# The output gate of a gated delta-rule attention kernel as three fp32r products instead of one fp32 product

## The chip, the cores and the metric

One Trainium2 chip, all 8 cores. Each core works on 2 of the 16 sequences, with the same weights. The metric is the device time of the slowest core, in microseconds.

## The reference

For 16 sequences of 256 tokens with 256 features, x + attention(layernorm(x)) + ffn(layernorm(x)). The part that the change touches is the output gate `g2`:

```python
q, k, v = short_conv(xn @ Wq), short_conv(xn @ Wk), short_conv(xn @ Wv)   # 16 heads of 128
g = exp(-softplus(xn @ Wfa @ Wfb + dt_bias) * exp(A_log))                 # decay
for t in range(T):                                                        # delta rule, per head
    S = S * g[t]; S = S + k[t] * ((v[t] - k[t] @ S) * beta[t]); o[t] = q[t] @ S
g2 = xn @ Wga @ Wgb                                                       # output gate, 128 per head
o = o * rsqrt(mean(o * o) + EPS) * norm_w * sigmoid(g2)
y = x + o @ Wo + ffn(xn)                                                  # ffn with ternary weights
```

`xn @ Wga` is one 128-column matrix for all heads; each head multiplies it by its own 128x128 block of `Wgb`.

## The kernel before

A core holds 512 tokens (2 sequences, 4 chunks of 128). The recurrence is done by a chunked form: within chunks a tree of levels (1, 2, 4, ... 128 tokens) builds the matrices of key and query products, a triangular inverse is built up by doubling (2, 4, ... 64), and then the output follows. The 16 heads go through a software pipeline written out by hand: in step `a` every engine works on the levels of head a, the inverse and the output of head b = a-1, the projections and convolutions of head c = a+1, the last scaling of head d = a-2, and the splitting of the weights of head e = a+2. The order on each engine is the order of the calls in its `step`; semaphores tie the engines together (`now` waits for a step of this head, `before` for that of the head before, `older` for two heads before). Step 0 also carries the ffn, step 15 and what is behind it the products with Wo (`head_out`, L686), which fill the gaps of PE there.

The projections are fp32 products done as three fp32r products (`three`, L356 to L358): high weight by high data, high weight by low data, low weight by high data. ACT makes the high part of a head's 128x896 weights by a rounding copy (`split`, L912), POOL the low part by a subtraction (`split`, L1472). The output gate is different: `gate2` (L526) is one fp32 product of `wgb` (the head's block of Wgb, 128x128, loaded by `load_wgb`, L326) and `gaT` (xn @ Wga transposed, 128x512, made once by ACT at L1037 in `first_head`). It writes the bank bG. In a step PE runs, at the doubling h = 16, inv_m (L448), level (L422), inv_t (L464, with L466 at h = 32), then `gate2`, and at h = 32 again inv_m. inv_m at h = 32 waits for `t16_ok`, the addition of DVE at L1165 for h = 16 (`inv_t`). ACT reads the gate at L900 (tanh).

Behind step 15 there is a drain: PE runs gate2 of head 15, inv_m for h = 2 (L448), then `out_norms` of head 14 (L532), which waits for POOL's sum of squares (`out_squares`, L1445), which waits for ACT's squares (`out_sq`, L906), which wait for the output product of head 14 (L514 to L516).

Of the kernel before, what the change touches and what calls it, by code (L numbers as in the profile page):

```python
# [7 lines left out]
F32 = mybir.dt.float32  # L8
F32R = mybir.dt.float32r
# [5 lines left out]
P = 128  # L15
# [73 lines left out]
def build(nc, x_d, wh_d, wgb_d, sm_d, wfg_d, wb_d, wo_d, nw_d, wup_d, wgt_d, wdn_d, const_d, out_d):  # L89

    ctx = ExitStack()
    with ctx:
        def sb(name, shape, dt=F32):

            return ctx.enter_context(nc.sbuf_tensor(name, shape, dt))
# [28 lines left out]
        xl = sb("xl", [P, KT, TOK], F32R)  # L124
        fh = sb("fh", [P, TOK], F32R)
        fl = sb("fl", [P, TOK], F32R)
        gaT = sb("gaT", [P, TOK])
        beta = sb("beta", [P, HEADS, NC])


# [6 lines left out]
        def free_slots(h0, n):  # L137
# [13 lines left out]
        whi = [sb(f"whi{p}", [P, WCOLS], F32R) for p in range(2)]  # L151
        wlo = [sb(f"wlo{p}", [P, WCOLS], F32R) for p in range(2)]
        wgb = sb("wgb", [P, P])
        sm = sb("sm", [P, 16])
        gbuf = sb("gbuf", [P, TOK])
        grel = sb("grel", [P, TOK])
# [49 lines left out]
            "ACT": ["tap_k", "tap_q", "tap_v", "g_read", "g_exp", "g_ln", "g_ready", "silu_k", "silu_q", "silu_v",  # L206
                    "ksq_ok", "v_norm", "q64_ok", "aq_ok", "ax_ok",
                    "m2_ok", "m4_ok", "m8_ok", "m16_ok", "m32_ok", "m64_ok", "t64_ok", "u0_ok", "u1_ok", "osq_ok", "sg_ok",
                    "wh_hi"],
            "DVE": [f"cv{j}_{n}" for j in (1, 2, 3) for n in "kqv"]  # L210
                   + ["ssk_ok", "rec_ok", "b2_ok", "kq1", "kq2", "kq4", "kq8",
                      "kq16", "kq32", "kq64", "kq128", "ev0", "ev1", "ev2", "ev4", "ev8", "ev16", "ev32",
                      "k64_ok", "t1_ok", "t2_ok", "t4_ok", "t8_ok", "t16_ok", "t32_ok", "s1_ok", "s2_ok", "s4_ok", "s8_ok", "s16_ok", "s32_ok", "r_ok", "og_raw", "st_ok",
                      "og_ok"],
            "POOL": ["wh_lo", "sm_ok", "g_sum", "os_ok", "kl2", "kl4", "kl8", "kl16", "kl32", "kl64", "kl128", "nh_ok",
                     "mb0", "mb1", "mb2", "wo_ok", "rr_ok"],
        }

# [6 lines left out]
        PER_CORE = {  # L225
            "PE": ["xT_mm", "f_mm", "ga_mm", "beta_mm", "down_mm", "heads_mm"],
            "ACT": ["xT_ok", "xh_ok", "fh_ok", "ga_ok", "beta_exp"],
            "DVE": ["bn_ok", "mv_ok", "xn_ok", "beta_1", "beta_ok", "xl_ok", "fl_ok", "res_ok", "out_ok"],
            "POOL": ["rstd_e", "rstd_ok"],
        }  # L230

# [32 lines left out]
        def before(eng, u, *names):  # L264

            for n in names:
                if u.n > 0:
                    eng.wait_ge(S[n], value(n, u.n - 1))
# [47 lines left out]
        @block.sync  # L316
        def _(sp):
            def load_w(u):

                before(sp, u, "wh_lo")  # L320
                sp.dma_start(wraw[:, :], wh_d[u.h]).then_inc(S["w_in"], 16)

            def load_wgb(u):

                before(sp, u, "gg_mm")
                sp.dma_start(wgb[:, :], wgb_d[u.h]).then_inc(S["wgb_in"], 16)  # L326

            sp.dma_start(xt[:, :, :], x_d).then_inc(S["x_in"], 16)
            for dst, src in ((cst[:, :], const_d), (smalls[:, :, :], sm_d)):
                sp.dma_start(dst, src).then_inc(S["const_in"], 16)  # L330
            for dst, src in ((wfg[:, :, :, :], wfg_d), (wb[:, :, :], wb_d)):
                sp.dma_start(dst, src).then_inc(S["gates_in"], 16)
            load_w(Unit(0))
            for dst, src, name in ((wup_in, wup_d, "up_in"), (wgt_in, wgt_d, "gate_in"), (wdn_in, wdn_d, "down_in")):
                sp.dma_start(dst, src).then_inc(S[name], 16)
            for dst, src in ((wo[:, :, :], wo_d), (nw[:, :], nw_d)):
                sp.dma_start(dst, src).then_inc(S["wout_in"], 16)
            load_w(Unit(1))
            for h in range(HEADS):
                if h + 2 < HEADS:  # L340
                    load_w(Unit(h + 2))
                load_wgb(Unit(h))

            for i in range(2):
                sp.wait_ge(S["out_ok"], i + 1)
                sp.dma_start(out_d[:, 2 * i:2 * i + 2, :], xt[:, 2 * i:2 * i + 2, :]).then_inc(S["out_done"], 16)
            sp.wait_ge(S["out_done"], 32)

        @block.tensor
        def _(pe):  # L350
# [167 lines left out]

            def gate2(u, c):

                pe.wait_ge(S["wgb_in"], u.dma)
                if c:
                    now(pe, c, "g_read")
                else:
                    now(pe, u, "v_norm")
                mm(bG[:, :], wgb[:, :], gaT[:, :], start=True, stop=True).then_inc(S["gg_mm"], 1)  # L526

            def out_norms(u):

# [233 lines left out]
        def _(act):  # L763
# [138 lines left out]
            def out_sq(u):  # L902
# [2 lines left out]
                before(act, u, "st_mm")  # L905
                A(osq[:, :], bS[:, :], ACT.Square).then_inc(S["osq_ok"], 1)  # L906

            def split(u, p):

                act.wait_ge(S["w_in"], u.dma)  # L910
                older(act, u, "proj_v", "wh_lo")
                A(whi[p][:, :], wraw[:, :], ACT.Copy).then_inc(S["wh_hi"], 1)  # L912

            def step(a, b, c, d, e, p):
# [12 lines left out]
                if c and a.h > 0:  # L927
                    gate_exp(c)
                    gate_ln(c)
                if e:  # L930
                    split(e, p)
                spare(a.h, 4)
# [93 lines left out]
            def first_head(gu, first):  # L1026

                tap(first, "k")
                gate_parts(first)
                tap(first, "q")  # L1030
                now(act, gu, "beta_mm")
                A(beta[:, :, :].rearrange("p h c -> p c h"), bB[:, 0:HEADS * NC].rearrange("p (c h) -> p c h", c=NC),
                  ACT.Exp, scale=-1.0).then_inc(S["beta_exp"], 1)
                gate_exp(first)
                gate_ln(first)
                now(act, gu, "ga_mm")
                A(gaT[:, :], bM[:, :], ACT.Copy).then_inc(S["ga_ok"], 1)  # L1037
                gate_out(first)
                silu_tables()
                silu(first, "k")  # L1040
                tap(first, "v")
                silu(first, "q")
                split(Unit(1), 1)
                expert(0)
                key_copies(first)
                expert(1)
                expert(2)
                expert(3)
# [7 lines left out]
            first_parts(gu)  # L1056
            first_head(gu, first)
            b, d = pipeline(step)
            gate2(b)
            for h in LEVELS[1:]:  # L1060
                inv_m(b, h)
# [8 lines left out]
        def _(ve):  # L1070
# [267 lines left out]
            def low_gates(gu):  # L1338

                now(ve, gu, "fh_ok")  # L1340
                TT2(fl[:, :], bG[:, :], fh[:, :].bitcast(F32), ALU.subtract).then_inc(S["fl_ok"], 1)

            def betas(gu):

                now(ve, gu, "beta_exp")
                TS(beta[:, :, :], beta[:, :, :], 1.0, None, ALU.add).then_inc(S["beta_1"], 1)
                now(ve, gu, "beta_1")
                nc.vector.reciprocal(beta[:, :, :], beta[:, :, :]).then_inc(S["beta_ok"], 1)
                now(ve, gu, "beta_ok")

            def first_head(gu, u):
# [10 lines left out]
                first(u)  # L1362
                expert(1)
                betas(gu)
                norms(u, 0)
                for j in (1, 2, 3):
                    conv(u, "v", j)
# [39 lines left out]
        def _(gp):  # L1407
# [54 lines left out]
            def scales(u):  # L1462
# [2 lines left out]
                before(gp, u, "rb_mm")  # L1465
                GT(rr[:, :], st[:, :], const(K_NHALF, NC), ALU.pow).then_inc(S["rr_ok"], 1)

            def split(u, p):

                now(gp, u, "wh_hi")  # L1470
                older(gp, u, "proj_v")
                GT(wlo[p][:, :], wraw[:, :], whi[p][:, :].bitcast(F32), ALU.subtract).then_inc(S["wh_lo"], 1)  # L1472

            def step(a, b, c, d, e, p):
# [8 lines left out]
                spare(a.h, 2)  # L1483
                up(a, 4)
                scaled_masks(a, 2)
                spare(a.h, 4)
                up(a, 8)
                if c and a.h > 0:
# [56 lines left out]
            for k in expert_turn(0, 0):  # L1545
                expert(k)
            b, d = pipeline(step)
            scales(d)
            out_squares(b, 1)
            scales(b)  # L1550
# [49 lines left out]
```

## Time and profile before

| | us |
|---|---|
| median of 3 runs | 557.29 (556.2 to 558.2) |
| the profiled execution, device time | 557.39 |
| its span, slowest core (core 7) | 555.5 |
| spans of the 8 cores | 550.8 to 555.5 |
| PE busy, of the span of core 7 | 503.3 |
| DVE busy | 394.5 |
| ACT busy | 338.3 |
| POOL busy | 321.9 |

The sum of the prediction is made against the profiled execution; its device time is 1.9 above its span. PE's busy time is that of matmul records, whose ends are modelled. An fp32 matmul on 128 rows leaves two records (x2), an fp32r matmul one. The granted TensorE clock is given as a share of 2.4 GHz: 1.00 is 2.4, 0.50 is 1.2.

### The profile page before, as it was taken

The page shows a single profiled execution, that of the slowest core. Times are in us where ns is not written, and L with a number is a line of the kernel's source. Part 1 is how long each engine was busy: PE and PEld are TensorE (multiplying, and loading weights), DVE is VectorE, ACT ScalarE, POOL GpSimd, SP SyncE. Part 2 cuts the span into 40 slices and gives each one's busy share as a digit, 9 for nine tenths or more (in the row PEclk, how much of TensorE's full clock was granted, in tenths as well). Part 3 has the DMA queues.
Part 4 walks back from the last instruction along what each step waited for, and adds up shares of the span by engine and source line. Part 5 has one row for each costly group of instructions (what it writes and reads, how often), then busy time and mean ns, then how long its engine had stood idle before and what let it go on. Part 6 is the DMA issues. An engine that isn't in the chain of part 4 may idle for free.

```text
span 555.5 us, 17454 instructions; the slowest of 8 cores (550.8 to 555.5 us)
## 1 busy us (share of the span) xinstructions
PE 503.3 (91%) x6738; PEld 396.5 (71%) x6738; DVE 394.5 (71%) x901; ACT 338.3 (61%) x701; POOL 321.9 (58%) x438
## 2 busy tenths in 40 slices
PE   1866688999999999999999999999999999999996
PEld 1555577777777777777777777777777777777774
DVE  5996776878787878787878787878787878642212
ACT  2464474776767676767676767676767676415120
POOL 2056594757575757575757575757575756541101
PEclk9978798999999999999999999999999999999997
DMA  8810001010101010101010101010101000000001
GB/s 232 301 39 1 1 2 34 8 35 7 35 8 36 8 34 7 36 7 35 6 36 7 35 7 35 7 34 8 36 6 36 7 2 8 1 2 6 1 2 39
DMA packets 6417, 16.51 MB, mean 30 GB/s; under 512 B 960, under 2 KB 3136, under 8 KB 5824
## 3 DMA queue, kind: packets, MB, share of 16 engines
q1 hardware_dynamic: 6336, 15.39, 9.1%
q8 instruction: 55, 0.90, 0.7%
q14 instruction: 26, 0.21, 0.1%
HBM read 14.86 MB, written 0.52 MB: 28 GB/s over the span
## 4 chain that ended last, share of the span: by engine, by line
PE 72%; issue 12%; DVE 10%; ACT 2%; DMA 2%; POOL 2%; SPq 0%; POOLq 0%; DVEq 0%; ACTq 0%
PE bank L422 10%; PE bank L464 8%; PE bank L448 7%; PE bank L356 6%; PE bank L358 4%; PE bank L357 4%; PE bank L439 3%; PE bank L686 3%; PE bank L526 3%; PE bank L539 3%; DMA slots<-wup_dram 2%; PE bank L466 2%; PE bank L514 2%; PE bank L431 2%; PE bank L474 2%
## 5 line engine op out<-in xcount | busy, mean ns | idle before, releaser
L1427 POOL TENSOR_TENSOR G<-G 128x256 f32<-128x256 f32 (+2 forms) x96 | 71.2, 742 | 84.7 <-PE bank L422 62.5
L1081 DVE SCALAR_TENSOR_TENSOR acc<-bank,sm,acc 128x510 f32<-128x510 f32 x144 | 106.5, 740 | 6.3 <-ACT acc L779 5.0
L1118 DVE TENSOR_TENSOR KQ<-KQ,G 128x512 f32<-128x512 f32 (+1 forms) x112 | 75.8, 677 | 28.9 <-PE bank L431 20.5
L1435 POOL TENSOR_TENSOR KL<-KL,G 128x256 f32<-128x256 f32 x96 | 70.0, 729 | 5.0 <-PE bank L431 5.0
L841 ACT ACTIVATE M<-bank 128x256 f32<-128x256 f32 x80 | 30.3, 379 | 68.6 <-PE bank L448 68.5
L1445 POOL TENSOR_TENSOR osq<-osq,qsq 128x512 f32<-128x512 f32 x16 | 20.4, 1277 | 85.9 <-ACT osq L906 85.9
L448 PEld LDWEIGHTS bank<-Tm,L 64*64 64x64 f32 x1280 | 44.3, 134 | 33.3 <-issue 33.1
L422 PE MATMUL bank<-KQ,KL 128*64 128x64 f32 x1280 | 55.3, 229 | 8.8 <-DVE AQc L1124 6.0
L779 ACT ACTIVATE acc<-bank,sm 128x512 f32<-128x512 f32 x48 | 33.0, 687 | 44.0 <-issue 38.9
L464 PE MATMUL bank<-M,Tt 64*64 64x64 f32 x1152 | 59.7, 224 | 0.0
L422 PEld LDWEIGHTS bank<-KQ,KL 128*64 128x64 f32 x1280 | 44.6, 138 | 20.8 <-issue 16.7
L448 PE MATMUL bank<-Tm,L 64*64 64x64 f32 x1280 | 54.5, 223 | 2.5 <-DVE Tm L1165 0.3
L464 PEld LDWEIGHTS bank<-M,Tt 64*64 64x64 f32 x1152 | 47.1, 134 | 8.4 <-issue 3.7
L1165 DVE TENSOR_TENSOR Tm<-bank,Tm 128x128 f32<-128x128 f32 (+1 forms) x80 | 22.9, 287 | 38.1 <-PE bank L464 28.2
L356 PE MATMUL bank<-xh,whi 128*128 128x512 f32 x96 | 47.8, 498 | 1.7 <-DVE xl L1336 0.8
L1458 POOL TENSOR_TENSOR mb<-cst,b2n 128x128 f32<-128x128 f32 x96 | 38.2, 417 | 3.9 <-DVE b2n L1105 3.7
L357 PE MATMUL bank<-xl,whi 128*128 128x512 f32 x96 | 38.3, 399 | 0.0
L358 PE MATMUL bank<-xh,wlo 128*128 128x512 f32 x96 | 38.1, 397 | 0.0
L1472 POOL TENSOR_TENSOR wlo<-wraw,whi 128x896 fp32r<-128x896 f32 x16 | 33.7, 2107 | 7.2 <-ACT whi L912 7.2
L686 PE MATMUL bank<-wo,OG 128*128 128x256 f32 x128 | 36.7, 413 | 0.8 <-DVE OG L1196 0.8
L1087 DVE TENSOR_TENSOR KQ<-kq,G 128x1024 f32<-128x1024 f32 x16 | 19.9, 1246 | 18.5 <-PE bank L439 18.5
L1134 DVE TENSOR_TENSOR L<-bank,mb 128x128 f32<-128x128 f32 x96 | 25.4, 265 | 9.2 <-POOL mb L1458 8.3
(154 smaller groups left out, 1208.8 us busy)
## 6 DMA issues: line engine op xcount, KB each, us to landing
wraw<-wh_dram SPq DMA_DIRECT2D x16, 448.0 KB, 3.4
wo<-wo_dram SPq DMA_DIRECT2D x1, 2048.0 KB, 20.4
slots<-wup_dram SPq DMA_DIRECT2D x1, 1024.0 KB, 11.0
slots<-wgt_dram SPq DMA_DIRECT2D x1, 1024.0 KB, 13.5
slots<-wdn_dram SPq DMA_DIRECT2D x1, 1024.0 KB, 15.8
wgb<-wgb_dram SPq DMA_DIRECT2D x16, 64.0 KB, 2.7
xt<-x_dram SPq DMA_DIRECT2D x1, 512.0 KB, 4.4
out_dram<-xt SPq DMA_DIRECT2D x2, 256.0 KB, 2.0
```

Source lines behind the costliest of these rows:

```text
L356: mm(bnk[:, :], whi[p][:, cols], hi, start=first, stop=False)
L357: mm(bnk[:, :], whi[p][:, cols], lo, start=False, stop=False)
L358: return mm(bnk[:, :], wlo[p][:, cols], hi, start=False, stop=last)
L422: last = mm(bnk[rows, c * H:(c + 1) * H].rearrange("p (k n h) -> p k n h", k=2, h=h), left[:, t0:t0 + H], right, start=True, stop=True)
L448: last = mm(bM[rows, c * H:(c + 1) * H], L[p][rows, LEVELS.index(h), c, :], Tm[rows, c, :], start=True, stop=True)
L464: last = mm(bT[rows, c * H:(c + 1) * H], Tt[rows, c, :], M[rows, c, :], start=True, stop=True)
L686: last = mm(out_cols(out_bank, c), OG[:, u.h, c * P:(c + 1) * P], wo[:, u.h, :], start=(u.h == 0 and c % 2 == 0), stop=(u.h == HEADS - 1 a ...
L1081: STT(a, s, sm[:, c0 + 3 - j:c0 + 4 - j], a, ALU.mult, ALU.add).then_inc(S[f"cv{j}_{n}"], 1)
L1118: TT2(o, o, g, ALU.mult).then_inc(S[f"kq{2 * h}"], 1)
L1427: GT(G[2 * h][:, :].unsqueeze(2), g2[:, :, 0, :], g2[:, :, 1, :], ALU.mult)
L1435: GT(o, s, g, ALU.mult).then_inc(S[f"kl{2 * h}"], 1)
L1458: last = GT(mb[:, n, :, :], const(K_SM + SB * n, SB).unsqueeze(1).to_broadcast([P, NC, SB]), b2n[:, :].unsqueeze(2).to_broadcast([P, NC, S ...
```

## The change

The gate product becomes three fp32r products of `gah`, `gal` (the high and low part of the shared 128x512 matrix, made once) and `wgh`, `wgl` (the parts of the head's block). ACT writes `gah` where it wrote `gaT`. DVE makes `gal` once, in `first_head` between `betas` and `norms`. For each head ACT rounds `wgb` into `wgh`, and POOL subtracts to get `wgl`, in the step before the product's place in PE's order; for head 15 both are behind the last step, ahead of the drain. PE waits for `wg_lo` instead of the DMA, and the next load of `wgb` waits for `wg_lo` instead of the product.

```diff
-        gaT = sb("gaT", [P, TOK])
+        gah = sb("gah", [P, TOK], F32R)
+        gal = sb("gal", [P, TOK], F32R)
...
+        wgh = sb("wgh", [P, P], F32R)
+        wgl = sb("wgl", [P, P], F32R)
...
             def load_wgb(u):
 
-                before(sp, u, "gg_mm")
+                before(sp, u, "wg_lo")
                 sp.dma_start(wgb[:, :], wgb_d[u.h]).then_inc(S["wgb_in"], 16)
...
             def gate2(u, c):
 
-                pe.wait_ge(S["wgb_in"], u.dma)
+                now(pe, u, "wg_lo")
+                if u.h == 0:
+                    now(pe, whole, "gal_ok")
                 if c:
                     now(pe, c, "g_read")
                 else:
                     now(pe, u, "v_norm")
-                mm(bG[:, :], wgb[:, :], gaT[:, :], start=True, stop=True).then_inc(S["gg_mm"], 1)
+                mm(bG[:, :], wgh[:, :], gah[:, :], start=True, stop=False)
+                mm(bG[:, :], wgh[:, :], gal[:, :], start=False, stop=False)
+                mm(bG[:, :], wgl[:, :], gah[:, :], start=False, stop=True).then_inc(S["gg_mm"], 1)
...
+            def split_gate(u):
+
+                act.wait_ge(S["wgb_in"], u.dma)
+                before(act, u, "gg_mm", "wg_lo")
+                A(wgh[:, :], wgb[:, :], ACT.Copy).then_inc(S["wg_hi"], 1)
...
                 if c and a.h > 0:
                     gate_exp(c)
                     gate_ln(c)
+                if b:
+                    split_gate(b)
                 if e:
                     split(e, p)
...
-                A(gaT[:, :], bM[:, :], ACT.Copy).then_inc(S["ga_ok"], 1)
+                A(gah[:, :], bM[:, :], ACT.Copy).then_inc(S["ga_ok"], 1)
...
             b, d = pipeline(step)
+            split_gate(b)
             gate2(b)
...
+            def low_out_gates(gu):
+
+                now(ve, gu, "ga_ok")
+                TT2(gal[:, :], bM[:, :], gah[:, :].bitcast(F32), ALU.subtract).then_inc(S["gal_ok"], 1)
...
                 betas(gu)
+                low_out_gates(gu)
                 norms(u, 0)
...
+            def split_gate(u):
+
+                now(gp, u, "wg_hi")
+                before(gp, u, "gg_mm")
+                GT(wgl[:, :], wgb[:, :], wgh[:, :].bitcast(F32), ALU.subtract).then_inc(S["wg_lo"], 1)
...
                 scaled_masks(a, 2)
+                if b:
+                    split_gate(b)
                 spare(a.h, 4)
                 up(a, 8)
...
             b, d = pipeline(step)
+            split_gate(b)
             scales(d)
             out_squares(b, 1)
```

How the instructions stand now, at three places. The first is POOL in a middle step, before and in the changed kernel (mb are the scaled masks, G and KL the products of a level, rr the last scale):

```order
L1427 TENSOR_TENSOR G<-G 128x64 [waits kq16,kl16,kl4,levels_mm]
L1435 TENSOR_TENSOR KL<-KL,G 128x64x4
L1458 TENSOR_TENSOR mb<-cst,b2n 128x128 [waits ev32,b2_ok]
L1458 TENSOR_TENSOR mb<-cst,b2n 128x128
L1427 TENSOR_TENSOR G<-G 128x32 [waits kq32,kl32,kl8,levels_mm]
L1435 TENSOR_TENSOR KL<-KL,G 128x32x8
```

```order
L1449 TENSOR_TENSOR G<-G 128x64 [waits kq16,kl16,kl4,levels_mm]
L1457 TENSOR_TENSOR KL<-KL,G 128x64x4
L1480 TENSOR_TENSOR mb<-cst,b2n 128x128 [waits ev32,b2_ok]
L1480 TENSOR_TENSOR mb<-cst,b2n 128x128
L1494 TENSOR_TENSOR wgl<-wgb,wgh 128x128 [waits gg_mm,wg_hi]
L1449 TENSOR_TENSOR G<-G 128x32 [waits kq32,kl32,kl8,levels_mm]
L1457 TENSOR_TENSOR KL<-KL,G 128x32x8
```

The subtraction `wgl` stands behind the third pair of masks and ahead of the level of 8; nothing else moved.

The second is POOL at the end of step 15 and behind it, before and in the changed kernel (the two osq rows are heads 14 and 15):

```order
L1435 TENSOR_TENSOR KL<-KL,G 128x8x32
L1435 TENSOR_TENSOR KL<-KL,G 128x2x64 [waits kl64,levels_mm]
L1445 TENSOR_TENSOR osq<-osq,qsq 128x512 [waits osq_ok]
L1466 TENSOR_TENSOR rr<-st,cst 128x4 [waits rb_mm,st_ok]
L1445 TENSOR_TENSOR osq<-osq,qsq 128x512 [waits osq_ok]
L1466 TENSOR_TENSOR rr<-st,cst 128x4 [waits rb_mm,st_ok]
```

```order
L1457 TENSOR_TENSOR KL<-KL,G 128x8x32
L1457 TENSOR_TENSOR KL<-KL,G 128x2x64 [waits kl64,levels_mm]
L1467 TENSOR_TENSOR osq<-osq,qsq 128x512 [waits osq_ok]
L1494 TENSOR_TENSOR wgl<-wgb,wgh 128x128 [waits gg_mm,wg_hi]
L1488 TENSOR_TENSOR rr<-st,cst 128x4 [waits rb_mm,st_ok]
L1467 TENSOR_TENSOR osq<-osq,qsq 128x512 [waits osq_ok]
L1488 TENSOR_TENSOR rr<-st,cst 128x4 [waits rb_mm,st_ok]
```

Here `wgl` of head 15 stands behind the sum of squares of head 14, which waits for `osq_ok`.

The third is PE at the same place, before and in the changed kernel (the first rows are the output product of head 14):

```order
L515 MATMUL bank<-AX,U 128x128
L516 MATMUL bank<-AQ,U 128x128
L526 MATMUL bank<-gaT,wgb 128x512 [waits v_norm,wgb_in]
L448 MATMUL bank<-Tm,L 64x64 [waits t1_ok,ev2,const_in]
L448 MATMUL bank<-Tm,L 64x64 x7
L532 MATMUL bank<-cst,osq 64x4 [waits og_raw,os_ok]
```

```order
L518 MATMUL bank<-AX,U 128x128
L519 MATMUL bank<-AQ,U 128x128
L531 MATMUL bank<-gah,wgh 128x512 [waits v_norm,wg_lo]
L532 MATMUL bank<-gal,wgh 128x512
L533 MATMUL bank<-gah,wgl 128x512
L451 MATMUL bank<-Tm,L 64x64 [waits t1_ok,ev2,const_in]
L451 MATMUL bank<-Tm,L 64x64 x7
L539 MATMUL bank<-cst,osq 64x4 [waits og_raw,os_ok]
```

Three products stand for one, and the first waits for `wg_lo` instead of `wgb_in`.

## Rows read from the trace of the kernel before

**Rows 1.** The page: span, busy time by engine, clock in 40 slices.

```profile
span 555.5 us, 17454 instructions; the slowest of 8 cores (550.8 to 555.5 us)
PE 503.3 (91%) x6738; PEld 396.5 (71%) x6738; DVE 394.5 (71%) x901; ACT 338.3 (61%) x701; POOL 321.9 (58%) x438
...
PEclk9978798999999999999999999999999999999997
```

**Rows 2.** Timeline of PE in step 7 (start us, us, engine, line).

```profile
270.23 0.68 PE L448 MATMUL bank<-Tm,L 64*64 64x64 f32 x16 [0.26 <-DVE Tm L1165]
...
271.45 0.68 PE L464 MATMUL bank<-M,Tt 64*64 64x64 f32 x16
272.06 1.13 PE L526 MATMUL bank<-gaT,wgb 128*128 128x512 f32 x2
273.26 0.68 PE L448 MATMUL bank<-Tm,L 64*64 64x64 f32 x16
```

**Rows 3.** Timeline of DVE in the same step.

```profile
266.33 0.29 DVE L1165 TENSOR_TENSOR Tm<-bank,Tm 128x128 f32<-128x128 f32 x1 [0.87 <-PE bank L464]
...
268.86 1.02 DVE L1118 TENSOR_TENSOR KQ<-KQ,G 128x512 f32<-128x512 f32 x1
269.80 0.28 DVE L1165 TENSOR_TENSOR Tm<-bank,Tm 128x128 f32<-128x128 f32 x1
...
272.84 0.28 DVE L1165 TENSOR_TENSOR Tm<-bank,Tm 128x128 f32<-128x128 f32 x1
```

**Rows 4.** Line L526 in the whole trace (ns min/median/max, starts).

```profile
L526 PE MATMUL bank<-gaT,wgb x32: 592/594/697, 105.4 to 513.3; 128*128 128x512 f32 x32
```

**Rows 5.** Timeline of PE in step 15, around the gate product of head 14.

```profile
497.95 1.12 PE L526 MATMUL bank<-gaT,wgb 128*128 128x512 f32 x2
498.91 1.03 PE L686 MATMUL bank<-wo,OG 128*128 128x256 f32 x4
```

**Rows 6.** Timeline of PE, a three-part product in that step.

```profile
275.56 0.50 PE L356 MATMUL bank<-xh,whi 128*128 128x512 f32 x1
...
276.45 0.68 PE L474 MATMUL bank<-Tm,LT 64*64 64x64 f32 x8
```

**Rows 7.** Groups of instructions (busy us, mean ns of one, idle).

```profile
L1458 POOL TENSOR_TENSOR mb<-cst,b2n 128x128 f32<-128x128 f32 x96 | 38.2, 417 | 3.9 <-DVE b2n L1105 3.7
...
L1472 POOL TENSOR_TENSOR wlo<-wraw,whi 128x896 fp32r<-128x896 f32 x16 | 33.7, 2107 | 7.2 <-ACT whi L912 7.2
...
L1341 DVE TENSOR_TENSOR fl<-bank,fh 128x512 fp32r<-128x512 f32 x1 | 0.7, 680 | 0.0
```

**Rows 8.** Timelines of ACT and POOL in the step of rows 2.

```profile
267.26 0.69 ACT L779 ACTIVATE acc<-bank,sm 128x512 f32<-128x512 f32 x1 [1.54 <-issue]
...
268.49 0.24 POOL L1427 TENSOR_TENSOR G<-G 128x32 f32<-128x32 f32 x1 [2.20 <-PE bank L422]
```

**Rows 9.** Timeline of PE behind the last step.

```profile
512.86 1.02 PE L526 MATMUL bank<-gaT,wgb 128*128 128x512 f32 x2
513.82 0.68 PE L448 MATMUL bank<-Tm,L 64*64 64x64 f32 x16
515.06 0.64 PE L532 MATMUL bank<-cst,osq 128*64 128x4 f32 x16 [0.56 <-POOL osq L1445]
```

**Rows 10.** Timelines of ACT and POOL behind the last step.

```profile
513.06 0.60 ACT L906 ACTIVATE osq<-bank 128x512 f32<-128x512 f32 x1 [1.69 <-PE bank L516]
...
513.74 1.27 POOL L1445 TENSOR_TENSOR osq<-osq,qsq 128x512 f32<-128x512 f32 x1 [7.45 <-ACT osq L906]
```

**Rows 11.** Timeline of PE in step 0, and the stretch behind its second row.

```profile
50.24 0.38 PE L659 MATMUL bank<-xh,wup 128*128 128x256 f32 x1 [3.06 <-DVE fu L1250]
...
84.84 1.96 PE L439 MATMUL bank<-KQ,KL 128*128 128x256 f32 x4 [2.05 <-issue]
...
84.00:90.00 6.00, 5.16 (x27) 4.84 (x28) 2.96 (x4) 2.47 (x6) 3.17 (x4) 0.72 0.23 74
```

**Rows 12.** Timeline of PE at the end of the program.

```profile
548.55 3.78 PE L686 MATMUL bank<-wo,OG 128*128 128x256 f32 x8 [0.78 <-DVE OG L1196]
```

More of the change, by code:

```diff
@@ L208, in build @@
                     "m2_ok", "m4_ok", "m8_ok", "m16_ok", "m32_ok", "m64_ok", "t64_ok", "u0_ok", "u1_ok", "osq_ok", "sg_ok",
-                    "wh_hi"],
+                    "wh_hi", "wg_hi"],
             "DVE": [f"cv{j}_{n}" for j in (1, 2, 3) for n in "kqv"]
@@ L214, in build @@
                       "og_ok"],
-            "POOL": ["wh_lo", "sm_ok", "g_sum", "os_ok", "kl2", "kl4", "kl8", "kl16", "kl32", "kl64", "kl128", "nh_ok",
+            "POOL": ["wh_lo", "wg_lo", "sm_ok", "g_sum", "os_ok", "kl2", "kl4", "kl8", "kl16", "kl32", "kl64", "kl128", "nh_ok",
                      "mb0", "mb1", "mb2", "wo_ok", "rr_ok"],
@@ L227, in build @@
             "ACT": ["xT_ok", "xh_ok", "fh_ok", "ga_ok", "beta_exp"],
-            "DVE": ["bn_ok", "mv_ok", "xn_ok", "beta_1", "beta_ok", "xl_ok", "fl_ok", "res_ok", "out_ok"],
+            "DVE": ["bn_ok", "mv_ok", "xn_ok", "beta_1", "beta_ok", "xl_ok", "fl_ok", "gal_ok", "res_ok", "out_ok"],
             "POOL": ["rstd_e", "rstd_ok"],
```

## The prediction

> **What bounds the kernel now.** I read the page first, then the timeline of one middle step on each engine, then the same at both ends of the program, and last the groups for prices. The page shows PE busy for 91% of the span and its clock at or near the full 2.4 GHz from slice 14 on [rows 1]. That alone would say that each microsecond taken from PE is a microsecond of time. The timeline of a step says otherwise at just the place of the change. PE's row of inv_m at 270.23 was released by DVE's addition L1165 with 0.26 of idle [rows 2]; that addition ran from 269.80 to 270.08 [rows 3], so a product follows the end of the addition it waits for by 0.15. Now the gate product: it starts at 272.06 and the next product, inv_m for h = 32, at 273.26, 1.20 later [rows 2]. That one waits for the addition that ran from 272.84 to 273.12 [rows 3], and 273.12 + 0.15 is 273.27. So it is DVE that sets the start behind the gate, though the row shows no idle: the modelled end of the gate product, 273.19, reaches nearly up to it. DVE in turn was released by PE at 266.33, after an idle 0.87 [rows 3], and from there to 273.12 it has 16 rows, none but the first with an idle mark. The loop of a step is therefore: PE up to the inverse product for h = 4, then DVE up to 273.12, then PE again. The gate product lies beside the DVE part. The 14 steps 1 to 14 all read alike: 1.20 from start to start, with 0.14 to 0.15 between DVE's end and PE's start.
>
> What the gate costs PE where DVE is not late is seen twice: in step 15 the next product starts 0.96 after it [rows 5], and behind the last step 0.96 as well [rows 9]. Its records are the same in kind throughout [rows 4]. So 0.24 of the 1.20 is waiting.
>
> **The product itself.** A three-part product of the same shape in a step, between 64-row products as the gate is, takes 0.89 from start to start [rows 6]. In steps 1 to 14 PE then arrives earlier at a DVE addition that has not moved: I take 0. The bounds are 0 (DVE decides) and 14 x (1.20 - 0.89) = 4.3 faster (PE decides). I take 0 because the 0.15 repeats in 14 steps, and I keep the other end for a rival. In step 15 the gain is 0.96 - 0.89 = 0.07.
>
> The Trainium skill (FP8 and Floating Point Precision, TensorE Precision Notes) says that a true FP32 product makes four passes through the array; three single passes would be three quarters of that. By that rule 0.96 becomes 0.72, and 16 gates give 3.8 instead of my 0.1, if nothing else waits.
>
> **The splits in the steps.** ACT's rounding of 128x128 is shorter than its 0.60 for 512 columns [rows 10]. It stands ahead of `split`, and the next ACT row, the tap at 267.26, has 1.54 of idle ahead of it [rows 8]: 0. If that cover were gone, taps and then DVE's convolutions would be late. POOL's subtraction stands ahead of the level of 8, whose row at 268.49 has 2.20 of idle ahead of it [rows 8]. Its price lies between 0.30 (896 columns of the same kind of subtraction take 2.11, a seventh is 0.30) and 1.27 (512 columns, [rows 10]); I take the 0.42 of a 128x128 POOL row [rows 7]. All of these fit into 2.20, so 0. The idle is in POOL's wait for PE, so KL is not later. SP's queue: the load of `wgb` goes out once POOL is done with the block, earlier than now, and has nearly a whole step to land. The loads of `wraw` behind it wait for `wh_lo`, which is later in either kernel. 0.
>
> **The start.** DVE gets one subtraction of 128x512 from a bank, 0.68 each by its twin L1341 [rows 7]. It stands in a stretch where DVE has no idle; PE waits for DVE soon after it, 3.06 ahead of the row at 50.24 [rows 11]. So I put all 0.68 on the path; the lower bound is 0, if something behind it absorbs it.
>
> **The drain behind step 15.** Now PE goes on from head 14's output to the gate of head 15 at 512.86 without a wait, then inv_m at 513.82, then `out_norms` at 515.06, which waited 0.56 for POOL's sum of squares [rows 9]. In the changed kernel the gate waits for `wg_lo` of head 15, and both splits stand behind the work that follows head 14's output. ACT: squares 513.06 to 513.66, then the rounding, under 0.60, so ready at 514.3 at the latest [rows 10]. POOL: the sum of squares 513.74 to 515.01 [rows 10], then the subtraction. PE can start at 515.01 + 0.42 + two handovers of some 0.03 = 515.5. That is 2.6 of idle where PE had none. Then 0.89 for the three products and 0.61 for inv_m (a group of sixteen 64-row records from start to start, 271.45 to 272.06 [rows 2]): `out_norms` starts at 517.0 instead of 515.06, by then without waiting. **+1.94.** Queued behind it on PE is everything left to the end, outputs and the inverse of head 15; PE is busy in nearly all of it [rows 1]. The bounds, by the price of the subtraction, are 1.8 and 2.8.
>
> **The clock.** In step 0 an idle of 3.06 stands ahead of the row at 50.24 and one of 2.05 ahead of the row at 84.84; around the second the stretch from 84 to 90 has a mean of 0.72, so (1 - 0.72) / 0.5 x 6 = 3.4 at the low level, 1.2 GHz [rows 11]. The new idle of 2.6 lies between those two, so I expect the clock to fall in the drain too, for about as long. The price: at the end eight rows of L686 take 3.78 [rows 12] against 2.06 for eight at full clock (twice the 1.03 for four, [rows 5]), a loss of 1.7 in 3.8; in 3.4 it is 1.5. The bounds are 0 (it holds) and 3.0 (twice as long). The longer idle of 2.6 over 2.05 makes me take the fall.
>
> The Trainium skill (TensorE: Matmul & The Clock Gate, HAM oscillation) says that waits between bursts of products let the gate throttle TensorE, so that the next burst begins slow. The rows of step 0 agree; none of before shows it in the drain.
>
> **The sum.** 557.39 (profiled execution; the median of the runs is 0.10 lower) + 0.68 - 0.07 + 1.94 + 1.5 = 561.44; less the 0.1, **561.3**.
>
> **The rivals.**
> 1. *The clock holds in the drain.* For it: the idle is shorter than 3.06, and PE is dense on both sides. Against it: the row of 2.05. 561.3 - 1.5 = 559.8. If the start also hides its subtraction, 559.1.
> 2. *PE decides behind the gate.* Then the whole 1.20 of a step is engine work and 14 x 0.31 = 4.3 comes back: 557.0 with the clock's fall, and 554.8 with the clock holding and the start hidden. This is the faster side. It decides once PE, not DVE's end plus 0.15, sets the start of inv_m at h = 32. For it: no idle is marked there. Against it: the 0.96 of step 15 and the constant 0.15. The rule of the passes belongs here: 0.96 to 0.72 gives 3.4 over 14 steps.
> 3. *POOL's subtraction slows the DVE part.* DVE's L1118 takes 1.02 beside a long POOL sum [rows 3] where 512 columns else take 0.68 [rows 7]. If `wgl` did that to one DVE row in each of 14 steps, 14 x 0.34 = 4.8: 566.1. Against it: at its place, around 266.3 to 266.7, DVE runs L1165 on a bank and a transpose.
>
> **How the numbers follow.** My forecast has 0.60, rival 1 0.22 (0.04 of it with the start hidden), rival 2 0.09, rival 3 0.04, and 0.05 is for a cover that hides most of the drain's wait. A difference of 0.3%, 1.7 us, is about what a measurement of this kernel can tell from no change: 559.0 and above is slower, 555.6 and below faster. Faster: the better half of rival 2, 0.05. The same: its other half, the hidden drain and a little of rival 1, 0.11. Slower: the rest, 0.84. The range, 558.9 to 563.0, takes in rival 1 and, above, the second 1.5 of clock; it leaves out rivals 2 and 3 and the hidden drain.
>
> **What would show it.** In a step: three products, then inv_m at h = 32 still 1.20 behind the first of them and 0.15 behind DVE, now with some 0.3 of idle marked; the same step length. `wgl` at about 0.42. In the drain: PE idle for 2.6 ahead of the gate of head 15, released by POOL's `wgl`, and a stretch of 1.2 GHz within some microseconds of it. I am wrong if a step gets shorter, if `wgl` costs over 1 us, or if the clock in the drain stays at 1.00.

## The result, and the profile after

The changed kernel takes 560.02 us, median of 5 runs (558.37 to 560.73), the kernel before on the same chip 556.2 (5 runs). The ratio is 1.0057, interval 1.0033 to 1.0080: slower by 3.2 us, between 1.8 and 4.5. The medians alone lie 3.8 apart, which is inside that interval. In some executions the cores of one die run at a lower clock and the time is some per cent longer; the medians below count these executions, the ratios leave them out.

The page of the changed kernel (slowest core: core 4; profiled execution 559.98):

```profile
span 558.1 us, 17549 instructions; the slowest of 8 cores (553.5 to 558.1 us)
...
PE 504.6 (90%) x6754; PEld 402.0 (72%) x6754; DVE 395.9 (71%) x902; ACT 341.6 (61%) x717; POOL 328.5 (59%) x454
...
PEclk9987798999999999999999999999999999999799
```

Two slices of the clock row differ from [rows 1] behind the start: the 38th fell to 7, and the last, a 7 before, is 9. Both are taken up below.

The middle step first, timeline of PE in step 7, which answers to [rows 2]:

```profile
270.97 0.51 PE L531 MATMUL bank<-gah,wgh 128*128 128x512 f32 x1
271.31 0.40 PE L532 MATMUL bank<-gal,wgh 128*128 128x512 f32 x1
271.55 0.40 PE L533 MATMUL bank<-gah,wgl 128*128 128x512 f32 x1
272.17 0.68 PE L451 MATMUL bank<-Tm,L 64*64 64x64 f32 x16 [0.22 <-DVE Tm L1181]
```

and the addition of DVE that it names, which answers to [rows 3]:

```profile
271.74 0.28 DVE L1181 TENSOR_TENSOR Tm<-bank,Tm 128x128 f32<-128x128 f32 x1
```

The next product still starts 1.20 behind the gate (270.97 to 272.17) and 0.15 behind DVE's end (272.02). PE is done earlier and waits visibly, with 0.22 marked where nothing was marked before. From gate to gate the usual step is 27.69 in both kernels.

Behind step 15, the timeline of PE, which answers to [rows 9]:

```profile
511.52 0.39 PE L519 MATMUL bank<-AQ,U 128*128 128x128 f32 x2
514.34 0.80 PE L531 MATMUL bank<-gah,wgh 128*128 128x512 f32 x1 [2.44 <-POOL wgl L1494]
514.94 0.63 PE L532 MATMUL bank<-gal,wgh 128*128 128x512 f32 x1
515.37 0.63 PE L533 MATMUL bank<-gah,wgl 128*128 128x512 f32 x1
515.92 1.12 PE L451 MATMUL bank<-Tm,L 64*64 64x64 f32 x16
516.97 1.02 PE L539 MATMUL bank<-cst,osq 128*64 128x4 f32 x16
517.92 2.08 PE L693 MATMUL bank<-wo,OG 128*128 128x256 f32 x4
```

what ACT and POOL did meanwhile, which answers to [rows 10]:

```profile
512.43 0.30 ACT L919 ACTIVATE wgh<-wgb 128x128 fp32r<-128x128 f32 x1
...
512.61 1.27 POOL L1467 TENSOR_TENSOR osq<-osq,qsq 128x512 f32<-128x512 f32 x1 [7.44 <-ACT osq L913]
513.83 0.46 POOL L1494 TENSOR_TENSOR wgl<-wgb,wgh 128x128 fp32r<-128x128 f32 x1
```

and the table by stretches around it (span, then busy us and count of PE, PEld, DVE, ACT and POOL, then the granted clock):

```profile
512.00:514.00 2.00, 0.00 (x0) 0.00 (x0) 0.69 (x1) 0.73 (x2) 1.39 (x2) 0.99 0.02 4
514.00:524.00 10.00, 9.66 (x75) 6.91 (x75) 0.90 (x3) 0.98 (x2) 1.31 (x2) 0.50 0.01 2
524.00:526.00 2.00, 2.00 (x14) 1.64 (x12) 0.00 (x0) 0.38 (x1) 0.00 (x0) 0.95 0.00 0
```

PE does nothing from 512 to 514, until POOL's `wgl` releases it, and `wgl` stands behind the sum of squares. Then PE works for 10 us at 1.2 GHz: four products of L693 take 2.08 where they take 1.03 at 2.4 GHz.

At the end of the program, which answers to [rows 12]:

```profile
552.76 1.99 PE L693 MATMUL bank<-wo,OG 128*128 128x256 f32 x8 [0.78 <-DVE OG L1212]
```

The eight rows that took 3.78 take 1.99. So a low stretch (a time in which the granted clock is 0.50) that was there before is gone.

The chain of milestones, read from the timelines of all 8 cores, puts the parts together (us). "Gate" is the first row of the gate product, and the drain is taken from the start of the last output product of head 14 to `out_norms` of head 14.

| | before, 8 cores | after, 8 cores | before, core 7 | after, core 4 |
|---|---|---|---|---|
| start to gate of head 0 | 100.7 to 105.4, mean 103.2 | 101.4 to 105.2, mean 103.5 | 105.4 | 104.4 |
| 13 steps, gate 0 to gate 13 | 360.5 to 361.0 | 360.7 to 360.9 | 360.70 | 360.77 |
| gate 13 to gate 14 | 31.83 | 31.83 | 31.82 | 31.82 |
| gate 14 to the last output product of head 14 | 14.80 | 14.64 | 14.80 | 14.63 |
| to `out_norms` of head 14 | 2.31 | 4.22 in core 1, else 5.19 to 5.35 | 2.31 | 5.35 |
| to `out_norms` of head 15 | 28.64 | 28.64 in core 1, else 30.40 to 31.86 | 28.64 | 31.86 |
| to the end | 9.14 in core 1, else 11.36 to 11.82 | 9.13 to 9.32 | 11.82 | 9.32 |

From slowest core to slowest core the columns add up to 555.5 and 558.15: -1.0 at the start (scatter, see below), +0.1 in the steps, -0.17, +3.04, +3.22, -2.50. The trace of one core, core 1, has the drain's wait without the fall of the clock: 4.22 - 2.31 = 1.91 for the wait alone.

### The profile page after: what moved, and what is told of

It reads as the page before. It is cut to its first block, busy times and chain, and to the rows that moved or that the text cites. A ratio compares the mean times of both kernels' runs of the same rounds, so it can differ in the third digit from the quotient of the medians.

```text
span 558.1 us, 17549 instructions; the slowest of 8 cores (553.5 to 558.1 us)
## 1 busy us (share of the span) xinstructions
PE 504.6 (90%) x6754; PEld 402.0 (72%) x6754; DVE 395.9 (71%) x902; ACT 341.6 (61%) x717; POOL 328.5 (59%) x454
## 4 chain that ended last, share of the span: by engine, by line
PE 67%; issue 14%; DVE 12%; DMA 2%; ACT 2%; POOL 1%; SPq 1%; POOLq 0%; DVEq 0%; ACTq 0%
PE bank L425 10%; PE bank L451 7%; PE bank L359 6%; PE bank L467 6%; PE bank L361 4%; PE bank L360 4%; DVE acc L1097 3%; PE bank L442 3%; PE bank L693 3%; PE bank L546 2%; DMA slots<-wgt_dram 2%; PE bank L469 2%; PE bank L517 2%; PE bank L434 2%; PE bank L477 2%
## 5 line engine op out<-in xcount | busy, mean ns | idle before, releaser
L693 PE MATMUL bank<-wo,OG 128*128 128x256 f32 x128 | 36.8, 413 | 0.8 <-DVE OG L1212 0.8
```

Source lines behind the costliest of these rows:

```text
L693: last = mm(out_cols(out_bank, c), OG[:, u.h, c * P:(c + 1) * P], wo[:, u.h, :], start=(u.h == 0 and c % 2 == 0), stop=(u.h == HEADS - 1 a ...
```

## The experiments

Each is an edit of the changed kernel, or, where it says so, of the kernel before. Ratios are to the kernel before, which took 556.6 to 556.9 in these batches. The first question was whether the wait behind step 15 explains the loss.

**The split of head 15 moved into step 15.** Changed kernel; the two calls behind the last step are gone:

```diff
                 if b:
                     gate2(b)
+                if a.h == HEADS - 1:
+                    split_gate(a)
...
-            split_gate(b)
             gate2(b)
...
                 up(a, 32)
+                if a.h == HEADS - 1:
+                    split_gate(a)
...
-            split_gate(b)
             scales(d)
```

> The changed kernel with both splits of head 15 moved from behind step 15 into step 15 (ACT behind its read of gate 14, POOL behind the level of 32). Theory A, the whole cost lies in the drain: PE's idle of 2.4 to 2.6 ahead of the gate of head 15 goes, out_norms of head 14 is about 2.2 behind the output product as before, the clock does not fall in the drain, and falls again at the end of the program as before. Time within 0.0 to +0.7 of the kernel before, ratio 1.000 to 1.001. Rival B, the cost comes from the load of the splits on ACT and POOL in all steps or from the start: the ratio stays near 1.0057.

Measured: 556.90, ratio 1.0001 (0.9988 to 1.0013). The drain is at 2.31 again, in all cores, and 28.64 behind it:

```profile
509.62 0.39 PE L519 MATMUL bank<-AQ,U 128*128 128x128 f32 x2
509.77 0.48 PE L531 MATMUL bank<-gah,wgh 128*128 128x512 f32 x1
510.08 0.39 PE L532 MATMUL bank<-gal,wgh 128*128 128x512 f32 x1
510.31 0.40 PE L533 MATMUL bank<-gah,wgl 128*128 128x512 f32 x1
510.64 0.68 PE L451 MATMUL bank<-Tm,L 64*64 64x64 f32 x16
512.04 0.63 PE L539 MATMUL bank<-cst,osq 128*64 128x4 f32 x16 [0.72 <-POOL osq L1468]
```

(timeline of PE, core 7.) The whole loss goes with the wait: what is left of the change, three products and two splits in each step and `gal` at the start, costs nothing that this run can tell, to within 0.7 us. PE is through the gate product earlier than before, and `out_norms` waits for POOL that much longer, 0.72 instead of 0.56 [rows 9], so the shorter product gains nothing here either. And the low stretch at the end came back, in 7 of 8 cores of the profiled execution.

**PE kept busy during the wait.** Changed kernel; eleven products, written over by the gate, ahead of the wait of head 15:

```diff
+                if u.h == HEADS - 1:
+                    now(pe, u, "v_norm")
+                    for _ in range(11):
+                        mm(bG[:, :], xh[:, 0, 0:P], xh[:, 0, :], start=True, stop=True)
                 now(pe, u, "wg_lo")
```

> The changed kernel with 11 additional fp32r products of 128x512 on PE in the drain, ahead of the wait for wg_lo of head 15; their results are overwritten. They take about 2.4, as long as the idle. Theory A, the fall of the clock in the drain comes from PE's idle: it does not fall there on any core, out_norms of head 14 still comes 1.9 later than before, and the stretch from there to out_norms of head 15 is back at 28.64. Time +1.8 to +2.5 over the kernel before if the clock falls at the end of the program, 2.4 less if it does not. Rival B, the fall has another cause (the three fp32r products, the drain as such): 1.2 GHz in the drain on most cores as in the changed kernel, and time +3 or more.

Measured: 556.47, ratio 0.9992 (0.9977 to 1.0008). The timeline of PE, core 4:

```profile
509.37 2.77 PE L527 MATMUL bank<-xh 128*128 128x512 f32 x11
512.09 0.50 PE L535 MATMUL bank<-gah,wgh 128*128 128x512 f32 x1
...
513.60 0.63 PE L543 MATMUL bank<-cst,osq 128*64 128x4 f32 x16
514.16 1.13 PE L697 MATMUL bank<-wo,OG 128*128 128x256 f32 x4
```

The drain takes 4.25, 1.94 over 2.31, in all 8 cores: the wait is as long as it was. But four products take 1.13 and the stretch behind is 28.64: the clock held in all 8. So the fall comes from PE's idleness, not from the wait as such, and it costs more than the wait. That this kernel is as fast as the one before does not mean that the wait is free. In its profile no core has the low stretch at the end (9.11 to 9.17), which makes up for the 1.94. And the time is that of the slowest core: averaged over all cores, in the executions that the ratio counts, the span is 1.35 longer than in the kernel before, uncertain by 0.14.

**More gate products in a step.** One, two or three more of them, in heads 0 to 13 of the changed kernel; their results are written over:

```diff
+                if u.h < HEADS - 2:
+                    for _ in range(3):
+                        mm(bG[:, :], wgh[:, :], gah[:, :], start=True, stop=True)
                 mm(bG[:, :], wgh[:, :], gah[:, :], start=True, stop=False)
```

Three ran first:

> The changed kernel with three more fp32r products (high by high, overwritten) ahead of the gate's three in steps 1 to 14. Each takes 0.23 to 0.24 of PE. Theory A, PE waits 0.24 behind the gate product in each step: of the 0.70 only 0.46 shows, start to start from the first gate product to inv_m is about 1.60 and a step is 0.4 to 0.46 longer, 13 steps 5.2 to 6.0. Rival B, PE was not waiting: 0.70 per step, 13 steps 9.1.

Measured: 566.70, ratio 1.0192 (1.0167 to 1.0218); 13 steps 365.6 to 366.0, the usual step 28.08. That is 5.0 over the 360.8 of the changed kernel, a little below theory A and far from B. From it I worked out the slack, and the next two tested it:

> The changed kernel with one more 128x512 fp32r product of the gate ahead of the three, in heads 0 to 13 (its result is written over). The run with three more put the step at 28.08 instead of 27.69; three products are 0.70 of PE (0.96 + the rest, by the starts 187.68 and 188.48, less the entry). That leaves 27.38 for a step that only PE decides, so a slack of 0.31 under DVE's 27.69. Theory A (PE waits for DVE's end by 0.31 a step): one more, 0.235, fits in: steps stay at 27.69, 13 steps at 360.8, time 560.0 +-0.5. Rival B (no slack, the additional products have a common price): 13 x 0.13 = 1.7, 13 steps at 362.4.

> The same with two more, 0.47 of PE. Theory A: 27.38 + 0.47 = 27.85 a step, 0.16 over 27.69, 13 steps at 362.9, time 562.2. Rival B: two thirds of the 5.0 of three more, 3.3, 13 steps at 364.1, time 563.4.

Measured with one: 560.41, ratio 1.0065 (1.0046 to 1.0083), the usual step 27.69. With two: 564.17, ratio 1.0136 (1.0105 to 1.0167), the usual step 27.84 to 27.85, 13 steps at 362.5 to 362.9. PE in step 7 with one and with two more, core 7:

```profile
270.98 0.40 PE L536 MATMUL bank<-gah,wgl 128*128 128x512 f32 x1
271.38 0.68 PE L451 MATMUL bank<-Tm,L 64*64 64x64 f32 x16
```

```profile
272.30 0.39 PE L536 MATMUL bank<-gah,wgl 128*128 128x512 f32 x1
272.62 0.68 PE L451 MATMUL bank<-Tm,L 64*64 64x64 f32 x16
```

With one more, inv_m starts 0.40 behind the last product, with two more 0.32, the engine's own distance. The steps came out as worked out: the first product is free, the second costs 0.15 and the third 0.24. The time with two, 564.2, was missed by 2.0 and lies nearer to the 563.4 of rival B; the steps, for which B had 364.1, decide for theory A. In 6 of its 8 cores the low stretch at the end is back (11.4 to 12.2 instead of 9.1), which theory A did not speak of.

**DVE's last addition moved ahead.** Does a step get faster once DVE is not late? One convolution of DVE goes behind the work that PE waits for, in the kernel before and in the changed one:

```diff
-                    if c:
+                    if c and h != 16:
                         between(fill[h][0])
                     if b:
                         inv_t(b, h)
                     masks(a, p, h)
+                    if c and h == 16:
+                        between(fill[h][0])
```

In the kernel before:

> The kernel before, with one convolution row of DVE (q, j = 2) moved in each step from ahead of the inverse addition for h = 16 to behind the masks of that level, so that the addition is 0.7 earlier. Theory A, DVE's addition sets PE's start behind the gate product: start to start falls from 1.20 to about 1.06, and a step by 0.14; 14 steps give 2.0 less than the kernel before, ratio 0.9964. Rival B, PE's own work fills the 1.20: steps unchanged, ratio 1.000. Rival C, the next wait takes it: the 1.20 falls, but the steps stay at 27.75.

Measured: 553.54, ratio 0.9937 (0.9920 to 0.9953). Timeline of PE, core 7:

```profile
184.91 1.13 PE L526 MATMUL bank<-gaT,wgb 128*128 128x512 f32 x2
185.96 0.68 PE L448 MATMUL bank<-Tm,L 64*64 64x64 f32 x16
```

and of DVE:

```profile
185.03 0.29 DVE L1165 TENSOR_TENSOR Tm<-bank,Tm 128x128 f32<-128x128 f32 x1
```

DVE is done 0.64 ahead of PE's start, so the 1.05 between the two rows of PE is its own. That is more than the 0.96 I had taken from step 15. The usual step fell from 27.69 to 27.60 and the 13 steps by 1.1, not by 1.8: below DVE's bound lay PE's own, only 0.09 lower. The rest of the gain, 2.3, is about what the low stretch at the end costs, which no core has here.

In the changed kernel:

> The same move of the convolution row in the changed kernel. Theory A: start to start from the gate's first product to inv_m falls from 1.20 to 0.89, 0.31 per step, 4.3 over 14 steps: 1.1 less than the kernel before, ratio 0.998, with the drain as in the changed kernel. The difference to the kernel before with the same move, leaving out the drain, is what the three products are worth when PE decides: 0.17 per step, 2.4. Rival B, PE decided all along: steps as in the changed kernel, ratio 1.0057. Rival C, the next wait takes it: start to start 0.89, steps at 27.75.

Measured: 559.98, ratio 1.0053 (1.0037 to 1.0069). Theory A, a step shorter by 0.31 and a time below the kernel before, was wrong, and rival C came: the usual step is 27.60 again. The gate takes 0.89 from start to start, 0.16 less than in the run before, and PE gives it back one row later (core 7):

```profile
187.92 0.50 PE L531 MATMUL bank<-gah,wgh 128*128 128x512 f32 x1
...
188.81 0.68 PE L451 MATMUL bank<-Tm,L 64*64 64x64 f32 x16
189.42 0.69 PE L425 MATMUL bank<-KQ,KL 128*64 128x64 f32 x16
190.38 0.24 PE L467 MATMUL bank<-M,Tt 64*64 64x64 f32 x1 [0.28 <-issue]
```

The view names no releaser for that idle. The same stretch on ACT does:

```profile
186.81 0.38 ACT L848 ACTIVATE M<-bank 128x256 f32<-128x256 f32 x1 [1.82 <-PE bank L451]
187.34 0.72 ACT L808 ACTIVATE G<-gbuf,sm 128x512 f32<-128x512 f32 x1
188.08 1.28 ACT L779 ACT_TABLE_LOAD   x1
189.38 0.63 ACT L821 ACTIVATE vv<-acc 128x512 f32<-128x512 f32 x1
189.92 0.37 ACT L848 ACTIVATE M<-bank 128x256 f32<-128x256 f32 x1
```

ACT reads the product for h = 32 (the row at 189.92), which inv_t needs, behind a scaling, a table load and a silu. Its end, 190.29, and 0.09 give PE's 190.38.

**That read moved ahead too.** In both kernels, together with the convolution; the changed kernel also with the split of head 15 in step 15:

```diff
-                silu(a, "v")
-                spare(a.h, 16)
                 if b:
                     inv_m(b, 32)
+                silu(a, "v")
+                spare(a.h, 16)
```

> The kernel before with the convolution row moved as in e5 and, on ACT, the read of inv_m for h = 32 moved ahead of silu of v. Theory C, after DVE's addition ACT's chain is the next to set PE (from the read of inv_m 16 over the table load to the read of inv_m 32, which held PE at 4.30 from inv_m 16 to inv_t 32 in e5 and e6 alike): now PE's own work sets it, 4.12 with the fp32 gate, and 13 steps take about 357.3, 2.3 less than e5. Rival D, yet another wait takes it: steps as in e5, 359.6.

> The early split with the same two moves. Theory C: from inv_m 16 to inv_t 32 takes 3.95 with the three products, 13 steps about 355, 2.2 less than e10; the time 5 to 6 less than the kernel before, ratio 0.990, and less by up to 2.4 again if the clock does not fall at the end. Rival D, another wait takes it: 13 steps at 357 to 359, no difference to e10 beyond 0.5.

Measured: 552.36, ratio 0.9933 (0.9913 to 0.9953), for the fp32 gate, and 549.83, ratio 0.9882 (0.9858 to 0.9906), for the three fp32r products. Neither has a low stretch in the drain or the long one at the end in its profile, and some 2 us of each gain is that missing stretch at the end. The usual step is 27.59 and 27.34; the 13 steps are 359.2 to 359.5 and 356.3 to 356.6. I had expected the first to gain over 2 from ACT's read; it gained 0.4, since with an fp32 gate PE itself sets the step once DVE is out of the way. With three products it does gain, though less than the 2.2 under an expected 357.3 that theory C said; the steps came out 1.5 above its 355:

```profile
183.98 0.50 PE L531 MATMUL bank<-gah,wgh 128*128 128x512 f32 x1
184.32 0.39 PE L532 MATMUL bank<-gal,wgh 128*128 128x512 f32 x1
184.55 0.40 PE L533 MATMUL bank<-gah,wgl 128*128 128x512 f32 x1
184.88 0.68 PE L451 MATMUL bank<-Tm,L 64*64 64x64 f32 x16
185.49 0.69 PE L425 MATMUL bank<-KQ,KL 128*64 128x64 f32 x16
186.10 0.27 PE L467 MATMUL bank<-M,Tt 64*64 64x64 f32 x1
```

(PE, core 7, the kernel at 549.83.) No idle stands behind the gate. So the change can gain 2.8 in the 13 steps (359.3 to 356.5 in the mean of the cores): 13 x 0.16 = 2.1 is the product, the other 0.7 was not placed. It showed only with both the wait for DVE and the wait for ACT gone (ACT's read alone was not moved in any run), and it stays only when the drain's wait is gone as well. This kernel beats both given ones.

**The subtraction at the start.** Two runs on the kernel whose split of head 15 is early. In one, three more 128x512 subtractions of the same bank, into buffers that are written again before they are read:

```diff
+                for x in (sg, OGr, osq):
+                    TT2(x[:, :], bM[:, :], gah[:, :].bitcast(F32), ALU.subtract)
                 TT2(gal[:, :], bM[:, :], gah[:, :].bitcast(F32), ALU.subtract).then_inc(S["gal_ok"], 1)
```

> The early split with three more subtractions of 128x512 on DVE in the start, into tiles that are not used yet, so the low part's price fourfold. Theory A, DVE's row is on the path of the start: the first gate product of step 1 comes 3 x 0.6 = 1.8 later in the mean of the cores than with the early split, and so does the time, ratio 1.003. Rival B, what follows absorbs it (the waits of the ffn, or the clock's stretches in step 0): no more than 0.5 later.

Measured: 557.86, ratio 1.0024 (1.0001 to 1.0047). The first gate product comes at 105.2 (mean of 8 cores) instead of 103.8, so 1.4 later, where theory A said 1.8 and rival B at most 0.5. In the other, the subtraction goes to the end of DVE's step 0:

```diff
                 betas(gu)
-                low_out_gates(gu)
...
+                if i == 0 and at == 64:
+                    low_out_gates(whole)
```

> The changed kernel with the split of head 15 in step 15 (as in the run that took the drain's wait away, 1.0001) and the subtraction of the low part of the shared matrix at the end of DVE's step 0 instead of in the middle of its start. If the 0.68 of DVE is on the path at the start, the first gate product comes 0.4 to 0.7 earlier and the ratio to the kernel before is 0.9990; if the start hides it, the ratio stays at 1.000 and the first gate product where it was, within the 2 us by which the low clock of the start scatters it from core to core.

Measured: 555.94, ratio 0.9984 (0.9962 to 1.0006); the first gate product at 103.6. The spans averaged over cores and runs, against those of the kernel before in the same batch, are +0.4 with the subtraction in its place, +0.6 with three more, -0.5 with it moved, each uncertain by 0.2 to 0.3. These averages hold the scatter of the end too: the low stretch there is in 7, 2 and 5 of the 8 cores of the three profiles, and it costs over 2 us each time, so they do not price the start. The first gate product does so more directly. Three more subtractions made it 1.4 later, nearly 0.5 each; the move made it 0.2 earlier. But the cores differ by 2 to 5 us at this point in every kernel, with low clock from 10 to 27 us in sum, and a mean of 8 is uncertain by about 0.5. The start is left open between 0 and 0.7, with the three more speaking for the upper part.

## Why the prediction was right, and where a step of it was not

The forecast was 561.3, with a range of 558.9 to 563.0, and the kernel takes 560.02. As a change it was about 4 over the median of 557.29 known then, and 3.2 was measured.

**A step of the pipeline: 0.** Right, and for the reason given. The 1.20 and the 0.15 stayed, and the step is 27.69 in both kernels. The DVE part has 15 rows and not the 16 of the prediction, which changes nothing. One more product in each of 14 heads was free, which rival 2 (PE decides) could not have allowed. That rival was nearer than I had it all the same: the step with the convolution moved shows PE's own bound 0.09 below DVE's. The wait inside the 1.20 was given too large, as 0.24: PE's own distance between 64-row products is 1.05, so 0.15 was waiting. That did not enter the sum.

**The product itself: 0.07 in step 15.** Mis-sized: it is 0.16. The 0.89 was read from a product that stands between 64-row products, the 0.96 of step 15 from one with a 128-row product behind it (and the 0.96 of the drain from one with a 128-row product ahead of it). Step 15 of the changed kernel, core 4:

```profile
496.99 0.50 PE L531 MATMUL bank<-gah,wgh 128*128 128x512 f32 x1
497.33 0.40 PE L532 MATMUL bank<-gal,wgh 128*128 128x512 f32 x1
497.57 0.39 PE L533 MATMUL bank<-gah,wgl 128*128 128x512 f32 x1
497.80 1.03 PE L693 MATMUL bank<-wo,OG 128*128 128x256 f32 x4
```

The third product is followed after 0.23 by a 128-row product here, and after 0.33 by a 64-row group in the rows of the kernel at 549.83; the first two take the same in both places (0.34 and 0.23). Like with like, the gate goes from 0.96 to 0.80 in step 15 and from 1.05 to 0.89 in a step. The Trainium skill (FP8 and Floating Point Precision, TensorE Precision Notes) gives four passes for FP32; three for four, as an estimate by that page, would have made 0.96 into 0.72. The trace does not agree to that extent: 0.80 is a sixth less.

**The splits in the steps: 0.** Right. `wgl` takes 0.46 for the 0.42 assumed and `wgh` 0.29; no idle of PE in steps 1 to 14 is released by either.

**The drain: +1.94.** Right. Core 1, whose clock held, shows 1.91, and the run with a busy PE 1.94. PE waits for `wgl` for 2.44 (predicted 2.6).

**The clock: +1.5.** The mechanism was right and the size was not. The fall came in 7 of 8 cores, and in 37 of the 40 profiled cores of the five kernels that have this wait, against none of the 64 cores of the other eight kernels (seven without the wait, one with PE kept busy in it). But the low stretch was 6.8 long in 6 cores and 10.2 in the slowest, not 3.4. The length was the weak step: it was taken from one stretch of step 0, while the slow rows of [rows 12], from which the price was taken, lie in one of 6.8 of the same trace:

```profile
545.73:552.56 6.83, 5.82 (x16) 4.26 (x16) 1.57 (x3) 0.00 (x0) 0.00 (x0) 0.50 0.05 19
```

This is a stretch of core 7 of the kernel before, with a granted clock of 0.50 throughout. In the changed kernel the fall cost 2.9 to 3.0 in the six cores with a stretch of 6.8 and 4.35 in the slowest core (5.35 - 4.22 and 31.86 - 28.64). The price of a stretch of 3.4 was well taken: where such a one came, in the changed kernel with the convolution moved, it cost 1.56 (30.20 - 28.64). The Trainium skill (TensorE: Matmul & The Clock Gate, HAM oscillation) says that a burst behind a wait begins slow. The trace agrees in part: in the slowest core the row at 514.34 is at 1.2 GHz from its start on, as its 0.80 beside the usual 0.50 shows, and in two more cores the clock fell ahead of the burst as well, but in four it fell 0.1 to 0.2 behind its start.

**The end: not in the prediction, -2.4.** I had used the slow eight rows of [rows 12] as a price and not asked whether they would stay slow. In the changed kernel none of the 8 cores has that stretch. Clock fall and end together made 4.35 - 2.50 = 1.85 in the slowest core where 1.5 was predicted. One error was 2.9 too little and the other 2.4 too much; that they nearly cancel is luck, and so is the nearness of the total as far as it rests on them.

**The start: +0.68.** Not confirmed and not refuted, see the last two runs. In the slowest cores the start was 1.0 shorter after than before, which is scatter between cores.

The rivals: that the clock holds was true of core 1 alone. That POOL's subtraction slows DVE was not seen, since the steps have the same length. That a cover hides the drain was not so.

## What to carry to other kernels

Removing work from the engine with the highest busy share gains nothing where another engine's result sets the next start. Compare the start distance behind the shortened work with the same distance at a place where nothing is late, and compare like neighbours with like. Behind the first wait look for the next: here DVE's bound of 27.69 lay over PE's 27.60, and that over ACT's at nearly the same 27.60, so two moves of other engines' work were needed before 2.8 us of PE's gain showed.

When operations are added to each turn of a pipeline, look at the turn that the loop does not cover: two calls placed behind the last step instead of in it cost the whole 3 us. And a new idle of PE is priced twice, by the wait and by the slower clock behind it.

## What the runs showed of the hardware

- The low stretch at the end of the program comes and goes with changes that lie far ahead of it. It was there in 7 of 8 cores of the kernel before, in 7, 5 and 2 of the three kernels with the early split and DVE's convolution in its place, in none of the changed kernel, in none of the kernels with the convolution moved but for one (4 of 8), in none with PE kept busy, and in 1, 6 and 3 of 8 with one, two and three more products (each time in one profiled execution). It costs 2.2 to 3.0 us each time. PE's idles there are the same with it and without it (0.30 and 0.78 ahead of the last two groups, before, after and with two more products). What decides it was not found; it is a scatter of over 2 us that has to be read off before two kernels are compared at 0.3%.
- Behind one and the same idle in the drain (from the last output product's start to the gate product 2.71 to 2.72, in all 40 cores of the five kernels that have it) the low stretch was 3.4 long in 5 cores, 6.8 in 30, 10.2 in 2, and absent in 3. It did not begin at one place: from 0.37 ahead of the first gate product to 2.13 behind it. The two of 10.2 began earliest (0.35 and 0.37 ahead) and the five of 3.4 latest (1.84 to 2.13 behind). What decides the moment was not found.
- Eleven 128x512 fp32r products in a row took 2.72 from the first start to the next product, 0.25 each, at a granted clock of 1.00.
